# Pair products of a recommendation tower: two samples per matmul, products transposed straight from PSUM, pairs as a ring

**Profile.** The page is one execution under the profiler, slowest core; times in us unless marked ns, Lnnn a source line. Parts: engine busy times, 40 slices in busy tenths (PEclk is TensorE's granted clock), DMA queues, the critical chain, the costliest instruction groups (busy, mean ns, idle before and its releaser), DMA issues.

```text
span 116.5 us, 3428 instructions
## 1 busy us (share of the span) xinstructions
PE 92.1 (79%) x1464; PEld 75.7 (65%) x1464; DVE 74.3 (64%) x99; ACT 71.2 (61%) x134; POOL 62.4 (54%) x67
## 2 busy tenths in 40 slices
PE   0029999995997689999999667499979879738892
PEld 0026788883865568888788445399959748637870
DVE  3199999999999999999992133312822442316310
ACT  5199799999999999999931513603432351205120
POOL 3777777767777777877776776776300000000000
PEclk9999999999999999999999999859999999999999
DMA  1889999699988461112111221222100000000000
GB/s 49 261 333 391 388 379 362 203 398 339 374 246 268 140 250 45 45 45 68 45 49 46 56 65 51 56 62 51 45 6 6 0 0 6 6 0 6 0 0 1
DMA packets 7425, 14.96 MB, mean 128 GB/s; under 512 B 2482, under 2 KB 2994, under 8 KB 7411
## 3 DMA queue, kind: packets, MB, share of 16 engines
q1 hardware_dynamic: 5490, 10.82, 26.8%
q0 software_dynamic: 1920, 3.94, 11.6%
HBM read 14.75 MB, written 0.00 MB: 127 GB/s over the span
## 4 chain that ended last, share of the span: by engine, by line
POOL 40%; PE 26%; issue 19%; DVE 6%; DMA 4%; ACT 3%; DVEq 0%; ACTq 0%
POOL rows L307 40%; PE prod_ps L360 10%; PE mlp_ps_dve L386 5%; PE mlp_ps_act L386 3%; DVE flipped_ps L448 3%; PE turned_ps L386 3%; DMA rows<-in_tbl,ids_sb 2%; ACT prods L421 2%; PE turned_ps L347 2%; DMA ids_sb<-in_ids 2%; PE turned_ps L398 1%; DVE packed L426 1%; DVE prods L421 1%; PE prod_ps L371 1%; PE mlp_ps_dve L406 1%
## 5 line engine op out<-in xcount | busy, mean ns | idle before, releaser
L307 POOL DMA_INDIRECT rows<-in_tbl,ids_sb x60 | 61.7, 1028 | 19.2 <-issue 18.0
L506 DVE TENSOR_TENSOR onehot<-ids_wide,prod_ps 128x1536 fp32r<-128x1536 int32 x24 | 40.9, 1745 | 3.2 <-DMA ids_wide<-in_ids_whole 3.2
L334 PE MATMUL turned_ps<-onehot,table_hi 128*128 128x512 f32 x56 | 17.3, 435 | 8.0 <-ACT table_hi L557 8.0
L360 PE MATMUL prod_ps<-rows_t 128*26 128x26 f32 x1024 | 12.7, 193 | 7.0 <-issue 6.0
L566 ACT ACTIVATE distance<-ids_wide,minus_row_no 128x512 f32<-128x512 int32 x24 | 16.1, 726 | 3.3 <-DMA ids_wide<-in_ids_whole 3.2
L334 PEld LDWEIGHTS turned_ps<-onehot,table_hi 128*128 128x128 f32 x56 | 11.1, 208 | 10.1 <-issue 7.9
L360 PEld LDWEIGHTS prod_ps<-rows_t 128*26 128x26 f32 x1024 | 10.7, 105 | 9.6 <-issue 7.7
L334 PE MATMUL turned_ps<-onehot,table_lo 128*128 128x512 f32 x56 | 16.1, 411 | 0.0
L498 DVE TENSOR_TENSOR table_lo<-table_sb,table_hi 128x1024 fp32r<-128x1024 f32 x12 | 14.5, 1214 | 0.0
L557 ACT CAST table_hi<-table_sb 128x1024 fp32r<-128x1024 f32 x12 | 12.8, 1070 | 0.6 <-DMA table_sb<-in_tbl 0.6
L334 PEld LDWEIGHTS turned_ps<-onehot,table_lo 128*128 128x128 f32 x56 | 11.1, 200 | 3.2 <-DVE table_lo L498 0.8
(11 more groups left out here) (52 smaller groups left out, 95.4 us busy)
## 6 DMA issues: line engine op xcount, KB each, us to landing
table_sb<-in_tbl SPq DMA_DIRECT2D x12, 512.0 KB, 6.9
ids_wide<-in_ids_whole SPq DMA_DIRECT2D x12, 256.0 KB, 5.8
rows<-in_tbl,ids_sb POOLq DMA_INDIRECT x60, 3.7
w_sb<-in_w SPq DMA_DIRECT2D x1, 768.0 KB, 7.8
w_sb<-in_w SPq DMA_DIRECT2D x1, 512.0 KB, 7.8
packed<-in_dense SPq DMA_DIRECT2D x1, 32.0 KB, 7.1
ids_sb<-in_ids SPq DMA_DIRECT2D x1, 30.0 KB, 1.8
w_sb<-in_w SPq DMA_DIRECT2D x1, 1.0 KB, 7.6
```

The costliest lines, as they stand in the source:

```text
L307: nc.gpsimd.indirect_dma_start(out=rows[:, c % ROWBUFS, slot - WHOLE, :], out_offset=None, in_=tables[slot][:, :], in_offset=bass.Indirect ...
L334: last = nc.tensor.matmul(ps[:].rearrange("d a b -> d (a b)")[:, 0:B], part[:, k % PARTBUFS, b * P:(b + 1) * P], onehot[:, k % PARTBUFS, b ...
L360: last = nc.tensor.matmul(fill_bank(x)[QUAD * s:QUAD * s + NF - 1, k, 1:NF], sample[:, 0:NF - 1], sample[:, 1:NF], start=True, stop=True)
L506: nc.vector.tensor_tensor(onehot[:, k % PARTBUFS, blocks[0]:blocks[-1] + 1, :], ids_wide[:, k % TABLEBUFS, :].unsqueeze(1).to_broadcast(sh ...
```

**Timings so far.**

| | before |
|---|---|
| median of three runs | 118.36 us |
| the profiled execution's own time | 118.39 us |
| its span | 116.5 us |
| mean granted TensorE clock | 0.984 of full speed |
| PE matmul busy | 92.1 us, 1464 records |
| PE weight load busy | 75.7 us, 1464 records |
| VectorE busy | 74.3 us, 99 instructions |
| ScalarE busy | 71.2 us, 134 instructions |
| GpSimd busy | 62.4 us, 67 instructions |

**Task.**

```python
e = jnp.stack([tbl_0[ids[:, 0]], ..., tbl_26[ids[:, 26]]], axis=1)   # 512 x 27 x 128
z = einsum('bnd,bmd->bnm', e, e)[every pair i < j]                   # 512 x 351
h = jnp.concatenate([z, dense_ctx], axis=1)                          # 512 x 367
h = jnp.maximum(h @ W_top1 + b_top1, 0.0)                            # 512 x 512
h = jnp.maximum(h @ W_top2 + b_top2, 0.0)                            # 512 x 256
y = h @ W_top3                                                       # 512 x 1
```

**Change tried.** A chunk's products now stay in one PSUM tensor of four banks. Each product matmul takes two neighbouring samples (64 columns of weights, 54 columns of data), and also makes the products of the one sample with the other, which are not used. VectorE transposes all products of a chunk from PSUM into SBUF (a region of the table buffers, of which there are four instead of five) with two instructions, appends the first 13 slots behind the 27th, and then each slot i is paired with the next 13 slots of the ring, so that a quadrant's 351 pairs are one copy with a slanted access pattern; VectorE and ScalarE take two quadrants each. The dense values come by three DMAs straight into the rows behind the transposed pairs, and the rows of the first layer's weights are ordered to match on the host. The layout of the transposed rows is padded to 32 slots, whose margins VectorE zeroes at the start. The order of the steps changes with it. The diff, cut to its core:

```diff
-    "wwgwwgwwgwwgwwgwwgwwgwwgwwgwwgwwwwgg"
-    "ffffpgffTf1fpg2fTf31gffp2T31gffffp2T3123"
+    "wwgwwgwwgwwgwwgwwgwwgwwgwwgwwgwwww"
+    "ffffpggffffpT1ffff2pT31gg2gg3ffffpT12T3123"
...
+def ring_places(n_slots, n_dense):
+
+    steps, tiles = n_slots // 2, 3
+    firsts = n_slots // tiles
+    dense = [(k * n_dense // tiles, (k + 1) * n_dense // tiles) for k in range(tiles)]
+    return steps, firsts, dense
...
-    TABLEBUFS = 5
+    TABLEBUFS = 4
...
+    STEPS_ROUND, FIRSTS, DENSE = ring_places(NF, NDENSE)
+    KT = len(DENSE)
+    PAIRS = FIRSTS * STEPS_ROUND
+    KSIZE = [PAIRS + hi - lo for lo, hi in DENSE]
+    TURNS = NF + STEPS_ROUND
+    PAIR = 2
+    assert FIRSTS * KT == NF and max(KSIZE) <= P
+    DVE_QUADS, ACT_QUADS = (2, 3), (0, 1)
...
-        rows_t = sb("rows_t", [P, CHUNKS, P, NF])
+        rows_t = sb("rows_t", [P, CHUNKS, P, QUAD])
...
-        prod_ps = [psum(f"prod_ps{i}", [P, 4, P]) for i in range(2)]
+        prod_ps = psum("prod_ps", [P, NQ, 2 * QUAD])
+        turn_banks = turned_ps + [prod_ps[:, NQ // 4 * i:NQ // 4 * (i + 1), :].rearrange("p (a t) j -> p a (t j)", t=2)
+                                  for i in range(WIDE_BANKS - 2)]
...
+        flipped = table_sb[:].rearrange("p k w -> p (k w)")[:, 0:PAIR * TURNS * QUAD].rearrange("p (h w) -> p h w", h=PAIR)
+
+        def ring(q):
+
+            buffer = flipped[QUAD * q:QUAD * (q + 1), q % PAIR, :]
+            return bass.AP(buffer.tensor, buffer.offset + QUAD,
+                           [buffer.ap[0], [QUAD + 1, NF], [QUAD, STEPS_ROUND]])
...
-                    sp.dma_start(packed[:, :, 0:NDENSE],
-                                 dense.rearrange("(c p) k -> p c k", p=P)).then_inc(layer_in, 16)
+                    for t, (lo, hi) in enumerate(DENSE):
+                        sp.dma_start(packed_t[PAIRS:KSIZE[t], t, :], dense[lo:hi, :]).then_inc(layer_in, 16)
...
-                bank_free(pe, "fill", x)
+                    wait(pe, flips_done, PAIR * c)
+                    if c == 0:
+                        pe.wait_ge(margins_zero, 1)
                 for k in range(FILLG):
                     m = FILLG * f + k
-                    for s in range(SQ):
-                        sample = rows_t[:, c, SQ * m + s, :]
-                        last = nc.tensor.matmul(fill_bank(x)[QUAD * s:QUAD * s + NF - 1, k, 1:NF],
-                                                sample[:, 0:NF - 1], sample[:, 1:NF], start=True, stop=True)
+                    for g in range(SQ // PAIR):
+                        first = SQ * m + PAIR * g
+                        two = rows_t[:, c, first:first + PAIR, :]
+                        last = nc.tensor.matmul(prod_ps[PAIR * QUAD * g:PAIR * QUAD * (g + 1), m, 0:PAIR * NF],
+                                                two.rearrange("d s i -> d (s i)"), two[:, :, 0:NF],
+                                                start=True, stop=True)
...
+                ps = turn_bank(turn_at["tiles", c])
                 pe.wait_ge(dve_packed, c + 1)
                 pe.wait_ge(act_packed, c + 1)
                 if c == 0:
                     pe.wait_ge(layer_in, LAYER_IN)
                 for k in range(KT):
-                    last = nc.tensor.transpose(bank("tiles", c)[0:KSIZE[k], k, :],
-                                               packed[:, c, k * P:k * P + KSIZE[k]], ident[:])
-                last.then_inc(filled, 1)
+                    last = nc.tensor.transpose(ps[0:PAIRS, k, :], packed[:, c % 2, k * PAIRS:(k + 1) * PAIRS], ident[:])
+                last.then_inc(tiled, 1)
...
-        def copy_fill(copy, x):
-
-            samples = slice(x[1] * FILLG, (x[1] + 1) * FILLG)
-            return copy(prods[:, 1:NF, samples].rearrange("p j m -> p m j"), fill_bank(x)[:, :, 1:NF])
-
-        def copy_pairs(copy, c, i, j, at, width):
-
-            first = QUAD * (j - (1, SPLIT_J)[i])
-            return copy(packed[:, c, at:at + 2 * width].rearrange("p (a i) -> p a i", a=2),
-                        flip_ps(c, i)[:, first:first + 2 * QUAD].rearrange("p (j i) -> p j i", i=QUAD)[:, :, 0:width])
+        def copy_ring(copy, c, q):
+
+            return copy(packed[QUAD * q:QUAD * (q + 1), c % 2, :].rearrange("p (i t) -> p i t", t=STEPS_ROUND), ring(q))
...
-            def flip(c, i, first, end):
-
-                at = QUAD * (first - (1, SPLIT_J)[i])
-                nc.vector.transpose(flip_ps(c, i)[:, at:at + QUAD * (end - first)],
-                                    prods[:, first:end, :].rearrange("p j m -> p (j m)")).then_inc(flipped, 1)
-
             def pack(c):
-                dve.wait_ge(dve_fill, FILLS // 2 * (c + 1))
-                dve.wait_ge(act_fill, FILLS // 2 * (c + 1))
-                if c > 1:
-
-                    dve.wait_ge(act_packed, c)
-                    dve.wait_ge(dve_packed, c)
-                flip(c, 1, SPLIT_J, NF)
-                flip(c, 0, 1, SPLIT_J)
-                dve.wait_ge(flipped, 2 * c + 2)
-                for place in DVE_PLACES:
-                    last = copy_pairs(nc.vector.tensor_copy, c, 0, *place)
+
+                dve.wait_ge(filled, FILLS * (c + 1))
+                if c == 0:
+                    dve.wait_ge(product_done, 2 * WHOLE)
+
+                wait(dve, act_packed, c)
+                wait(dve, dve_packed, c)
+                for h in range(PAIR):
+                    nc.vector.transpose(flipped[:, h, 0:NF * QUAD],
+                                        prod_ps[:, :, NF * h:NF * (h + 1)].rearrange("p m j -> p j m")
+                                        ).then_inc(flips_done, 1)
+                dve.wait_ge(flips_done, PAIR * (c + 1))
+                nc.vector.tensor_copy(flipped[:, :, NF * QUAD:TURNS * QUAD], flipped[:, :, 0:STEPS_ROUND * QUAD]
+                                      ).then_inc(rounds_closed, 1)
+                dve.wait_ge(rounds_closed, c + 1)
+
+                wait(dve, tiled, c - 1)
+                for q in DVE_QUADS:
+                    last = copy_ring(nc.vector.tensor_copy, c, q)
                 last.then_inc(dve_packed, 1)
...
-            for ps in prod_ps:
-                nc.vector.memset(ps[:], 0.0).then_inc(prod_ps_zero, 1)
+            nc.vector.memset(rows_t[:, :, :, NF:QUAD], 0.0).then_inc(margins_zero, 1)
...
             def pack(c):
-                act.wait_ge(flipped, 2 * c + 1)
-                for place in ACT_PLACES:
-                    last = copy_pairs(nc.scalar.copy, c, 1, *place)
+
+                act.wait_ge(flips_done, PAIR * (c + 1))
+                act.wait_ge(rounds_closed, c + 1)
+
+                wait(act, tiled, c - 1)
+                for q in ACT_QUADS:
+                    last = copy_ring(nc.scalar.copy, c, q)
                 last.then_inc(act_packed, 1)
 
             def tiles(c):
 
-                wait(act, layer1, 2 * c)
-                act.wait_ge(filled, fill_at["tiles", c] + 1)
-                for k in range(KT):
-                    last = nc.scalar.copy(packed_t[0:KSIZE[k], k, :], bank("tiles", c)[0:KSIZE[k], k, :])
-                last.then_inc(tiles_copied, 1)
+                act.wait_ge(tiled, c + 1)
+                nc.scalar.copy(packed_t[0:PAIRS, :, c * P:(c + 1) * P],
+                               turn_banks[bank_at[turn_at["tiles", c]]][0:PAIRS, 0:KT, :]).then_inc(tiles_copied, 1)
```

More of the change, by code:

```diff
@@ L62, in dlrm_tower_kernel @@
     NG = NF - WHOLE
-    B, NDENSE = dense.shape
+    NDENSE, B = dense.shape
     H1, H2 = w2.shape
@@ L85, in dlrm_tower_kernel @@
     assert all(t.shape[0] == TROWS for t in tables[:WHOLE]) and P * BLOCKS == TROWS
-    PLACES, NPACKED = pair_places(NF, NDENSE)
-    KT = -(-NPACKED // P)
-    KSIZE = [min(P, NPACKED - k * P) for k in range(KT)]
+    STEPS_ROUND, FIRSTS, DENSE = ring_places(NF, NDENSE)
[6 more added lines that the diff above has]
+    DVE_QUADS, ACT_QUADS = (2, 3), (0, 1)
     HALF = T1 // 2
@@ L106, in dlrm_tower_kernel @@
     turns = [(step, x[0] if step == "whole" else x) for step, x in plan
-             if step == "group" or step == "whole" and x[1] == 1]
+             if step in ("group", "tiles") or step == "whole" and x[1] == 1]
     def groups_of(c):
@@ L115, in dlrm_tower_kernel @@
     bank_at = [n % (WIDE_BANKS if n <= LAST_WHOLE else 2) for n in range(len(turns))]
-    fills = [(step, x) for step, x in plan if step in ("fill", "tiles")]
-    fill_at = {t: n for n, t in enumerate(fills)}
     with ExitStack() as ctx:
@@ L141, in dlrm_tower_kernel @@
         onehot = sb("onehot", [TP, PARTBUFS, BLOCKS, B], F32R)
-        prods = sb("prods", [P, NF, NQ])
-        packed = sb("packed", [P, CHUNKS, NPACKED])
-        packed_t = sb("packed_t", [P, KT, P])
+        packed = sb("packed", [P, 2, KT * PAIRS])
+        packed_t = sb("packed_t", [P, KT, B])
         w1_sb = sb("w1_sb", [P, KT, H1])
@@ L154, in dlrm_tower_kernel @@
         turned_ps = [psum(f"turned_ps{i}", [P, TG, P]) for i in range(2)]
[L156 to L160, removed]
-        prod_ps = [psum(f"prod_ps{i}", [P, 4, P]) for i in range(2)]
```

(97 more changed lines are left out.)

**Forecast.** Table stage to about 64 us, then TensorE's chain: from 64.6, products 19.2, exposed transpose 2.4 and remaining work 20 put the last first layer at 106.2 us, before an 8.2 us tail: 2.1 us less span, 115.6 us, range 111 to 120.

**Effect.** The kernel now needs 11.9% more time.

The changed kernel takes 132.63 us (median of four runs, 132.25 to 133.32) against 118.62 us for the kernel before, run beside it: a ratio of 1.119, 95% interval 1.1125 to 1.1254. It is 12% slower. Disturbed executions are left out of every ratio but not of the medians, so a ratio is not exactly the quotient of two medians. The profiled execution took 132.66 us, with a span of 130.8 us.

What follows compares the result with a forecast made beforehand.

Steps and rivals of the forecast that it cites:

- the work that stays on TensorE (layers, transposes, copies between): TensorE's work besides products and one exposed transpose, until the last first layer starts at about 106.2 us: 20 us.
- the long packing: VectorE's transposes, ring closing and copies, some 4.2 us a chunk; after the second chunk hidden behind layers of another chunk.
- The products: TensorE's product matmuls, 256 instead of 512 and twice as wide: 4.8 us a chunk, no gain and no loss.
- the slow end: Whole kernel at about 122 us if products cost 6.4 us a chunk; chance of slower by over 2% 0.16.
- The feared loss of overlap between column groups: On TensorE, wider products lose overlap and cost 6.4 us a chunk, twice 3.2; the strongest way to a slower kernel.
- The packing: On VectorE two transposes of about 2.4 us; with the ring's closing and copies some 4.2 us; PSUM copies of 0.5 go.
- The second chunk's wait for the transposes: With only one product buffer, the second chunk's products on TensorE wait 2.4 us for VectorE's transposes.
- The start: First product on TensorE waits only for the table stage and starts near 64.6 instead of 65.9 us, gaining 1.3 us.
- The end behind the last first layer: The tail of the kernel after the last first layer's start, claimed to stay at 8.2 us.
- The gain that was forecast: Whole kernel: 2.1 us less span, perhaps 0.5 to 1 us more from shorter gaps; faster by over 2% chance 0.5.

**Why the prediction was wrong.**

The main cause of the 14 us: in the changed order, ScalarE copies a chunk's transposed tiles only after the next chunk's pack copies, for which it must first wait on VectorE. TensorE's first layers for three chunks therefore waited 4.42, 3.23 and 4.51 us, 12.2 us together, and then ran at about half clock for most of their length, 15.3 us together where the same layers took 8.8 us with the copies moved ahead. The 12.2 us and the 6.5 us more in the layers are over the 14 us, since the products gave some back, 0.7 us a chunk. Moving the tile copy ahead of the pack in ScalarE's list alone brought the kernel to 121.03 us, moving one output copy ahead of the pack on VectorE as well to 118.08 us; TensorE's list, the products and the packing were untouched.

- **The step that failed.** The prediction counted 20 us for "the work that stays on TensorE (layers, transposes, copies between)" and held the long packing to be hidden behind layers of another chunk. Those layers were thus taken to run while the packing ran. But the copy of their tiles runs on ScalarE, and its list has the packing ahead of it. The layers could not cover the packing because they waited for it. Measured from the first product, the last first layer was forecast 41.6 us later (106.2 less 64.6) and came 57.1 us later (122.71 less 65.60). Less four products of 3.97 us and the wait of 1.4 us for the second chunk's transposes, the term of 20 us measured 39.8 us. With the two copies moved the last first layer came 42.0 us after the first product (108.67 less 66.64). That this is so close to 41.6 is luck: the term, for which the prediction named no rows, is still 24.8 us there, and the products (15.9 us instead of 19.2) and the wait for the transposes (1.4 instead of 2.4) happen to make up for it. In the Trainium skill, "PSUM — Partial Sum Buffer", section "Engine vs sequencer instructions", the queues of ScalarE and VectorE are called strict FIFO; the trace agrees, with ScalarE idle for 3.49 us in front of a pack copy while the tile copy behind it was ready.
- **What was not in the sum at all.** Behind each wait TensorE came back at about half clock. With TensorE kept busy by unneeded transposes through the same waits, the kernel took 127.27 instead of 132.63 us and the layers ran at 1.00. The Trainium skill, "TensorE: Matmul & The Clock Gate", section "What's actually happening", says that the slow clock is the default state and activity lifts it; these rows agree, with the clock at 0.50 to 0.63 behind the waits and 1.00 where the wait was filled.
- **The products.** Forecast at 4.8 us a chunk, "no gain and no loss", and at worst 6.4 us, which would have brought the slow end. They took 3.97 us without an issue gap, where the kernel before needed 4.7 us (12.7 busy and 6.0 of issue idle, over four chunks). The feared loss of overlap between column groups did not happen to that extent. The forecast named this as the way in which the kernel could turn out slower; it turned out slower for another reason.
- **The packing.** Transposes of 2.4 us and a whole of 4.2 us were forecast; 2.06 and 4.35 us were measured (the latter from the last products' end at 108.88 to ScalarE's last pack copy at 113.23 us). The second chunk's wait for the transposes was forecast at 2.4 us and took 1.4 us beyond work that ran in it.
- **The start.** Forecast at 64.6, it came at 65.60 us, since the first product waited 1.10 us for ScalarE's 1.01 us copy of the last table's rows. Of the gain of 1.3 us over the 65.9 us before, 0.3 us was left, and with the two copies moved, when the table stage ended later, nothing (66.64 us). The end behind the last first layer, forecast at 8.2 us, took 8.1 us.
- **The gain that was forecast.** 115.6 us is 0.977 of the 118.36 us before. With the copies in place the ratio was 0.987, with an interval from 0.970 to 1.0045 that holds both the forecast and no gain. Whether the new products and packing are worth anything was not settled.

**What to carry to other kernels.**

An order string shared by all engines is as many lists as there are engines, and each must be read by itself: for every step that TensorE needs next, look at what stands ahead of it in the list of the engine that makes it, and at what that waits for. Work can cover a long step only if none of its own inputs stands behind that step in some engine's list. Price a wait of several microseconds on TensorE higher than its length, since the layer behind it may run at half clock; here 12.2 us of waiting brought 6.5 us more (15.3 less 8.8). And when a wait that was taken away leaves another in its place, look for one that used to end just before it.

**What the runs showed of the hardware that was not expected.**

- The clock was 0.50 to 0.63 in the stretches behind waits of 3.23 to 4.51 us, and 0.61 behind one of 2.87 us with the tile copy alone moved (90.4 to 94.8 us). With both copies moved, where the longest wait behind the first product was 1.4 us, the granted clock stayed at 1.00 from 62 us on. The longest wait does not decide it alone, though: in the kernel before, the clock was 0.54 and 0.50 from 75.0 to 77.7 us, behind issue gaps of 1.25 and 1.57 us, and stayed at 1.00 behind one of 2.04 us at 101.86 us.
- The issue gaps in the products, 6.0 us in the kernel before and 8.3 us in its run with the new order, are absent in all traces of kernels with the wider products, which have half as many product matmuls. What made the gaps was not isolated.
- Two VectorE transposes with 128x864 elements straight from PSUM, read with a stride, took 1.06 us each; in the kernel before 128x832 elements from contiguous SBUF into PSUM took 1.13 us, in two instructions. An element thus took 1.23 ns (1060 by 864) from PSUM with a stride and 1.36 ns (1130 by 832) from SBUF; since the destinations and the number of instructions differ too, this does not price the source or the stride by itself.
- The table stage's last product started at 63.43 us in the changed kernel and between 63.55 and 65.04 us in four runs with the same work up to there. That spread was not followed up.
